# Last stage of an attention and mixture-of-experts kernel: another queue for the weights, eight gather buffers, gathers in pairs, one tile per slot in seven slots

## The chip, the cores and the metric

The kernel runs on one core of a Trainium2 chip. That core has a matrix engine (TensorE, PE), three elementwise engines (VectorE or DVE, ScalarE or ACT, GpSimd or POOL), an engine that only issues transfers (SyncE, SP) and 16 DMA engines that move data between HBM and the on-chip memory. The metric is the device time of one execution in microseconds. Three runs of the kernel before took 1034.3, 1035.74 and 1036.74 us; the median is 1035.74 us.

## The reference

Input x has 32 sequences of 128 tokens and 128 features. The layer is a cross-attention with 16 heads against a context, then a block of causal self-attention and a top-2 mixture of 8 experts:

```python
x = x + _L0_xattn_ref(_layernorm(x), ctx_768, Wq, Wk, Wv, Wo, bo)
# then, on layernorm(x), added to x:
h = layernorm(x, ln1_scale, ln1_shift); x = x + attention(h, wq, wk, wv, wo, bo)
h = layernorm(x, ln2_scale, ln2_shift); x = x + moe_ff(h, gate_w, w1, w2, w3)

# moe_ff: every token goes to its two best experts
topk_scores, topk_idx = jax.lax.top_k(xf @ gate_w, 2)
weight = sum(one_hot(topk_idx, 8) * softmax(topk_scores)[..., None], axis=1)
h = silu(einsum('td,edh->eth', xf, w1)) * einsum('td,edh->eth', xf, w2)
out = einsum('etd,te->td', einsum('eth,ehd->etd', h, w3), weight)
```

There are 4096 tokens, each with 128 features; an expert has w1 and w2 of 128x256 and w3 of 256x128, all float32.

## The kernel before, in words

The 32 sequences form 8 groups of 4. Every engine runs one loop over **slots** s (lines 505, 777, 935, 1373, 1621), and each step of the computation has a fixed slot. There is no scheduler: the order on an engine is the order of the calls in that loop, and engines meet only by semaphores. Slot s handles unit s of cross-attention (up to slot 127) and unit s - 22 of self-attention (up to slot 149). A group's routing (gate scores, the two best experts, a rank for every token) runs in the slots behind its self-attention; for group 7 its last steps are the second normalisation on POOL in slot 152 (`root_2`), the gate in slot 153, the rank in slot 154, the row numbers on DVE in slot 155 (`place_index`) and the scatters on POOL in slots 155 and 156.

The expert work is done on sorted rows. POOL scatters the normalised token rows into a table `srt` in HBM by expert (line 1602, an indirect DMA of 128 rows). The table is cut into **tiles** of 128 rows that belong to one expert. There are three phases, groups 0 to 3, 4 to 6 and 7, with 39, 31 and 15 tiles, 85 in all (tiles 0 to 38, 39 to 69, 70 to 84). Tiles 0 to 17 are worked off early, one in two slots; tiles 18 to 84 are the late ones (`in_tail`), and the change touches these. A late tile passes these steps:

- `load_tile` (SP): read the tile's expert e and row block n from a table into registers (lines 480 and 481), load the 128 rows (line 488, 64 KB) and the expert's weights (line 491, 384 KB). Buffers for 8 tiles (`RING`).
- `turn` (PE, line 748): transpose the rows; `turn_copy` (DVE, line 1351) scales them into `hmt`.
- `up` (PE, line 762): four matmuls, written as x8 in the trace, into the bank `ps_ga` for tile 18, `ps_px` for tile 19 and so on in turn; tanh (ACT, line 832); `gated` (DVE, lines 1339 and 1344).
- `down` (PE, line 772), a copy (ACT, line 838) that waits until the copy four tiles before has been stored, and the store back into `srt` (SP, line 496).

`up_slot` (lines 80 to 92) says in which slot a tile's `up` runs: two tiles per slot from slot 132 on, called the first and the second half of the slot. Tile 39, the first of the second phase, has slot 143; tile 70, the first of the third, slot 159; tile 84, the last, slot 166. A tile is loaded three slots before its `up`, or two at the start of a phase, where SP also waits for the list of tiles and for the phase's scatters.

When all tiles of a phase are stored, POOL gathers the results for each sequence (line 1616): two indirect DMAs, one for each of a token's two experts, into one of two buffers `eg`. Such a pair has slot `gather_slot`, one pair per slot: 145 to 160 for phase 0, 161 to 172 for phase 1, 173 to 176 for phase 2. In the slot after, `combine` on DVE (lines 1366 and 1369) waits for the pair and adds both results, weighted, to the accumulator; one slot later SP stores 64 KB to the output (line 503). With two buffers a gather waits for the combine two pairs before it (line 1614).

Of the kernel before, what the change touches and what calls it, by code (L numbers as in the profile page):

```python
# [20 lines left out]
P = 128  # L21
# [17 lines left out]
HALVES = 2  # L39
BUFS = 3  # L40
RING = 8
EO_RING = 4


# [14 lines left out]
def build(nc, n_groups, phases, x, ctx, Wq, Wk, Wv, Wo, biases, wkq, w_rest, w_moe, out):  # L59
# [21 lines left out]
    for p, gs in enumerate(phases):  # L81
        first_free = max(first_free, UNITS * gs[-1] + (FIRST_TILE if later(gs[-1]) else FIRST_TILE_LAST))
        while len(up_slot) < tile0[p] + tiles_of[p]:
            up_slot.append(first_free)
            up_half.append(0)
            if first_free <= A_END:
                first_free = first_free + 2 if first_free < A_END - 1 else A_END + 1
                continue
            if len(up_slot) < tile0[p] + tiles_of[p]:
                up_slot.append(first_free)  # L90
                up_half.append(1)
            first_free += 1
# [11 lines left out]
    done_at = 0  # L104
    for p, gs in enumerate(phases):
        done_at = max(done_at, up_slot[tile0[p] + tiles_of[p] - 1] + 3)
        for g in gs:
            for b in range(NB):
                gather_slot[NB * g + b] = done_at
                done_at += 1  # L110
    LAST = max(gather_slot.values()) + 3

    def at_slot(s, r):
        g, left = divmod(s - r, UNITS)
# [55 lines left out]
    with es:  # L170
        def sb(name, shape, dt=F32):
            return es.enter_context(nc.sbuf_tensor(name, shape, dt))
# [4 lines left out]
        def sem(name):  # L177
            return es.enter_context(nc.semaphore(name))
# [18 lines left out]
        iota8 = sb("iota8", [P, EXPERTS])  # L197
        iota_t = sb("iota_t", [P, max(tiles_of)])
        mt_hi = sb("mt_hi", [DE, HEADS, P], F32R)
        mt_lo = sb("mt_lo", [DE, HEADS, P], F32R)  # L200
        wv_hi = sb("wv_hi", [DE, HEADS * DH], F32R)
        wv_lo = sb("wv_lo", [DE, HEADS * DH], F32R)
# [97 lines left out]
        um = sb("um", [P, 2 * P])  # L300
        gm = sb("gm", [P, 2, 2, P])
        eo = sb("eo", [P, 2, P])
        eg = sb("eg", [P, 2, 2, P])

        wq_in = at("wq_in", [P, HEADS * DH], F32, k_diag0)
        wk_in = at("wk_in", [DE, HEADS * DH], F32, k_diag0 + 4 * 1024)
# [1 line left out]
        wkt = at("wkt", [P, 8, DE], F32, k_diag0 + 12 * 1024)  # L308
        late_rows = [at(f"late_rows{i}", [P, RING // 2, P], F32, o) for i, o in enumerate((g_hi0, g_lo0))]
        late_wst = [at(f"late_wst{i}", [P, RING // 2, 3, HID], F32, o + 2 * 1024) for i, o in enumerate((g_hi0, g_lo0))]  # L310
        late_eo = at("late_eo", [P, EO_RING, P], F32, hat_hi0)
        wv_in = at("wv_in", [DE, HEADS * DH], F32, q_stk0)
        qkw_in = at("qkw_in", [P, 2, P], F32, q_stk0 + 4 * 1024)
# [76 lines left out]
        gathered, comb0_done, comb_done = [sem(f"gathered{i}") for i in range(2)], sem("comb0_done"), sem("comb_done")  # L390

        block = es.enter_context(nc.Block())

# [2 lines left out]
        def _(sp):  # L396
# [74 lines left out]
            def load_tile(i):  # L471
                p = tile_phase[i]
                if i == tile0[p]:
                    sp.wait_ge(list_step, R3 * (p + 1))
                    for m in range(4):
                        n = sum(HALVES * g + hf <= HALVES * phases[p][-1] + 1 and (HALVES * g + hf) % 4 == m
                                for g in range(NG) for hf in range(HALVES))
                        if n:
                            sp.wait_ge(scattered[m], 64 * n)
                e = sp.value_load(tl[0:1, 0, i:i + 1], min_val=0, max_val=EXPERTS - 1)  # L480
                n = sp.value_load(tl[0:1, 1, i:i + 1], min_val=0, max_val=blocks_of[tile_phase[i]] - 1)
                block_no[i] = n
                prior = i - BUFS if not in_tail[i] else i - RING if i - RING >= T0 else -1
                if i == T0:
                    sp.wait_ge(sa_done, NU)
                if prior >= 0:
                    sp.wait_ge(hmt_done, prior + 1)
                sp.dma_start(rows_of(i), srt[p][bass.ds(n, 1)].rearrange("n p d -> p (n d)")).then_inc(landed(i, "rows")[0], 16)
                if prior >= 0:
                    sp.wait_ge(dn_done, prior + 1)  # L490
                sp.dma_start(wst_of(i).rearrange("p m h -> p (m h)"),
                             w_moe[bass.ds(e, 1)].rearrange("e p h -> p (e h)")).then_inc(landed(i, "weights")[0], 16)
# [4 lines left out]
                    stored(i)[0], 16)  # L497

            def store_out(s):
                for n, t in gather_slot.items():  # L500
                    if t + 2 == s:
                        sp.wait_ge(comb_done, sum(u <= t for u in gather_slot.values()))
                        sp.dma_start(out_v[n // NB][:, n % NB, :], acc[:, n, :]).then_inc(out_stored, 16)

            for s in range(FIRST, LAST + 1):
# [304 lines left out]
        def _(act):  # L810
# [124 lines left out]
            for s in range(FIRST, LAST + 1):  # L935
# [23 lines left out]
        def _(dve):  # L959
# [398 lines left out]
                dve.tensor_copy(eo_of(i), down_bank(i)).then_inc(eo_done, 1)  # L1358

            def combine(s):  # L1360
                for k, (n, t) in enumerate(sorted(gather_slot.items(), key=lambda item: item[1])):
# [4 lines left out]
                    dve.scalar_tensor_tensor(out=acc[:, n, :], in0=eg[:, k % 2, 0, :], scalar=pp[:, 0, n:n + 1],  # L1366
                                             in1=acc[:, n, :], op0=ALU.mult, op1=ALU.add).then_inc(comb0_done, 1)
                    dve.wait_ge(comb0_done, k + 1)
                    dve.scalar_tensor_tensor(out=acc[:, n, :], in0=eg[:, k % 2, 1, :], scalar=pp[:, 1, n:n + 1],  # L1369
                                             in1=acc[:, n, :], op0=ALU.mult, op1=ALU.add).then_inc(comb_done, 1)  # L1370

            weights()
# [82 lines left out]
        def _(pool):  # L1455
# [148 lines left out]
                                                        scattered[(HALVES * g + n) % 4], 16)  # L1604

            def gather(s):
                for k, (n, t) in enumerate(sorted(gather_slot.items(), key=lambda item: item[1])):
                    if t != s:
                        continue
                    p = phase_of[n // NB]  # L1610
                    for i in range(tile0[p] + tiles_of[p] - 4, tile0[p] + tiles_of[p]):
                        pool.wait_ge(*stored(i))
                    if k >= 2:
                        pool.wait_ge(comb_done, k - 1)
                    for i in range(2):
                        pool.indirect_dma_start(eg[:, k % 2, i, :], None, srt_rows[p],  # L1616
                                                bass.IndirectOffsetOnAxis(idx[:, i, n:n + 1], 0)).then_inc(gathered[k % 2], 16)

            tables_once()
            clear_k()  # L1620
# [50 lines left out]
```

## Time and profile before

| | |
|---|---|
| median of three runs | 1035.74 us |
| the profiled execution: its time | 1037.0 us |
| its span, first to last instruction | 1035.2 us |
| busy in the span: PE, DVE, ACT, POOL | 82%, 68%, 60%, 58% |
| mean granted TensorE clock | 0.937 |
| DMA over the span | 102 GB/s on average, 203 to 212 GB/s between about 880 and 985 us |

The shares are averages over stages with different limits. Cross-attention ends at about 780 us; self-attention and late tiles overlap until about 904 us; then tiles, gathers and the last routing are left, and from 1003 us gathers alone. Only what lies behind 780 us is touched by the change, so that stretch is to be read by itself: who waits for whom in it, and where each slot begins. A slot's beginning can be seen in the rows of line 762: from tile 18 on there are two a slot.

### The profile page before, as it was taken

The page shows a single profiled execution, that of the slowest core. Times are in us where ns is not written, and L with a number is a line of the kernel's source. Part 1 is how long each engine was busy: PE and PEld are TensorE (multiplying, and loading weights), DVE is VectorE, ACT ScalarE, POOL GpSimd, SP SyncE. Part 2 cuts the span into 40 slices and gives each one's busy share as a digit, 9 for nine tenths or more (in the row PEclk, how much of TensorE's full clock was granted, in tenths as well). Part 3 has the DMA queues.
Part 4 walks back from the last instruction along what each step waited for, and adds up shares of the span by engine and source line. Part 5 has one row for each costly group of instructions (what it writes and reads, how often), then busy time and mean ns, then how long its engine had stood idle before and what let it go on. Part 6 is the DMA issues. An engine that isn't in the chain of part 4 may idle for free.

```text
span 1035.2 us, 22741 instructions
## 1 busy us (share of the span) xinstructions
PE 851.4 (82%) x6596; PEld 680.3 (66%) x6596; DVE 704.7 (68%) x2028; ACT 617.1 (60%) x2722; POOL 603.5 (58%) x666
## 2 busy tenths in 40 slices
PE   4898898899889979979997999899978677766640
PEld 3677776677667767757775787778757566665540
DVE  4566577777677767767777888687777476766442
ACT  3676677777677767767775777677645344422210
POOL 2257367766857685777667666766384232645345
PEclk8899899999899989999998999899999899988985
DMA  9990300220031013002201241133144555777752
GB/s 290 288 256 1 112 22 9 65 73 17 12 96 49 14 37 92 22 19 63 67 24 47 87 128 53 52 95 114 49 122 150 173 166 166 205 212 203 209 165 61
DMA packets 125641, 105.77 MB, mean 102 GB/s; under 512 B 14736, under 2 KB 112272, under 8 KB 125520
## 3 DMA queue, kind: packets, MB, share of 16 engines
q1 hardware_dynamic: 121424, 95.92, 31.6%
q0 software_dynamic: 4096, 8.40, 2.7%
q8 instruction: 56, 0.92, 0.4%
q14 instruction: 65, 0.53, 0.2%
HBM read 61.68 MB, written 42.60 MB: 101 GB/s over the span
## 4 chain that ended last, share of the span: by engine, by line
PE 44%; DVE 13%; POOL 12%; issue 11%; SPq 8%; ACT 8%; DMA 4%; POOLq 0%; DVEq 0%
PE ps_tt L623 4%; PE ps_tt L596 4%; PE ps_sa L520 4%; PE ps_wo L636 3%; ACT p_a L905 3%; ACT p_b L916 3%; PE ps_sa L522 3%; PE ps_sa L521 3%; PE ps_ob L662 2%; DMA late_rows<-srt 2%; PE ps_oa L649 2%; PE ps_ga L520 2%; POOL srt L1602 2%; DVE pt_b L1063 2%; DVE nmax_a L1039 2%
## 5 line engine op out<-in xcount | busy, mean ns | idle before, releaser
L1526 POOL TENSOR_TENSOR p_a<-p_a,rden_a 128x512 f32<-128x512 f32 x128 | 133.3, 1041 | 214.4 <-DVE rden_a L1069 214.2
L916 ACT ACTIVATE p_b<-ps_sb,nmax_b 128x128 f32<-128x128 f32 x512 | 183.2, 391 | 26.5 <-DVE nmax_b L1046 26.5
L1533 POOL TENSOR_TENSOR p_b<-p_b,rden_b 128x512 f32<-128x512 f32 x128 | 133.3, 1042 | 100.0 <-DVE rden_b L1075 99.7
L905 ACT ACTIVATE p_a<-ps_sa,nmax_a 128x128 f32<-128x128 f32 x512 | 180.7, 370 | 3.4 <-DVE nmax_a L1039 2.9
L895 ACT ACTIVATE v_a<-ps_oa 128x256 f32<-128x256 f32 x128 | 49.2, 385 | 149.3 <-PE ps_oa L522 148.2
L916 ACT ACTIVATION_READ_ACCUMULATOR p_b<-ps_sb,nmax_b 128x1 f32 x512 | 118.4, 231 | 0.0
L1039 DVE TENSOR_REDUCE nmax_a<-ps_sa 128x4 f32<-128x512 f32 x128 | 87.8, 686 | 44.9 <-PE ps_sa L522 43.5
L1081 DVE TENSOR_TENSOR g_lo<-ps_ga,g_hi 128x512 fp32r<-128x512 f32 x128 | 88.1, 688 | 35.3 <-ACT g_hi L924 32.3
L1063 DVE COPY pt_b<-ps_tt 128x512 f32<-128x512 f32 x128 | 88.4, 691 | 28.5 <-PE ps_tt L623 26.4
L905 ACT ACTIVATION_READ_ACCUMULATOR p_a<-ps_sa,nmax_a 128x1 f32 x512 | 107.3, 210 | 0.0
L1055 DVE COPY pt_a<-ps_tt 128x512 f32<-128x512 f32 x128 | 87.8, 686 | 23.2 <-PE ps_tt L596 21.6
L1046 DVE TENSOR_REDUCE nmax_b<-ps_sb 128x4 f32<-128x512 f32 x128 | 87.2, 681 | 14.4 <-PE ps_sb L574 14.3
L1616 POOL DMA_INDIRECT eg<-srt,idx x64 | 61.1, 955 | 56.1 <-DVE acc L1369 36.8
L623 PE MATMUL ps_tt<-ident,p_b 128*128 128x128 f32 x512 | 79.0, 277 | 13.5 <-DVE pt_a L1055 11.0
L924 ACT ACTIVATE g_hi<-ps_ga 128x512 fp32r<-128x512 f32 x128 | 80.8, 631 | 13.2 <-PE ps_ga L522 13.2
L596 PE MATMUL ps_tt<-ident,p_a 128*128 128x128 f32 x512 | 80.6, 281 | 9.7 <-DVE base L1244 8.0
L636 PEld LDWEIGHTS ps_wo<-wo_sb,ot_a 128*128 128x128 f32 x512 | 78.2, 194 | 10.9 <-issue 0.2
L649 PE MATMUL ps_oa<-pt_a,v_a 128*64 128x128 f32 x1024 | 84.6, 286 | 0.1
L1602 POOL DMA_INDIRECT srt<-nrm,idx x64 | 64.7, 1011 | 25.4 <-issue 14.4
L636 PE MATMUL ps_wo<-wo_sb,ot_a 128*128 128x128 f32 x512 | 79.0, 277 | 0.0
L574 PE MATMUL ps_sb<-k_diag,q_stk 128*128 128x512 f32 x128 | 77.1, 603 | 0.0
L623 PEld LDWEIGHTS ps_tt<-ident,p_b 128*128 128x128 f32 x512 | 58.1, 142 | 20.1 <-issue 19.9
(209 smaller groups left out, 2209.0 us busy)
## 6 DMA issues: line engine op xcount, KB each, us to landing
late_wst<-in_w_moe SPq DMA_DIRECT2D x67, 384.0 KB, 3.5
srt<-zeros SPq DMA_DIRECT2D x16, 1024.0 KB, 9.3
kqs<-kq_hi SPq DMA_DIRECT2D x32, 256.0 KB, 2.4
wst<-in_w_moe SPq DMA_DIRECT2D x18, 384.0 KB, 3.2
q_stk<-kqs SPq DMA_DIRECT2D x64, 96.0 KB
k_diag<-kqs SPq DMA_DIRECT2D x128, 48.0 KB
late_rows<-srt SPq DMA_DIRECT2D x67, 64.0 KB, 2.4
srt<-late_eo SPq DMA_DIRECT2D x67, 64.0 KB, 2.8
```

What stands on the lines that cost most here:

```text
L596: mm = pe.transpose(tt[:, tok(h)], p_a[:, u % 2, h, :], ident[:])
L623: mm = pe.transpose(tt[:, tok(h)], p_b[:, w % 2, h, :], ident[:])
L636: mm = pe.matmul(pwo[:, tok(b)], ot_a[:, u % 2, i, :], wo_sb[:, 2 * hq + i, :], start=(u % UNITS == 0 and i == 0), stop=(hq == 3 and i == ...
L649: mm = pe.matmul(oa[r, tok(h // 2)], v_a[:, u % 2, h, :], pt_a[:, h, :], start=True, stop=True)
L905: a = act.activation(p_a[:, u % 2, h, :], sa[:, tok(h)], ACT.Exp, bias=nmax_a[:, u % 2, h:h + 1], accum_out=den_a[:, u % 2, h:h + 1])
L916: a = act.activation(p_b[:, w % 2, h, :], psb[:, tok(h)], ACT.Exp, bias=nmax_b[:, w % 2, h:h + 1], accum_out=den_b[:, w % 2, h:h + 1])
L1039: dve.tensor_reduce(nmax_a[:, u % 2, :], sa[:].rearrange("q (h k) -> q h k", h=Q4), AX, ALU.max, negate=True).then_inc(maxa_done, 1)
L1055: dve.tensor_copy(pt_a[:].rearrange("p h q -> p (h q)"), tt[:]).then_inc(pta_done, 1)
L1063: dve.tensor_copy(pt_b[:].rearrange("p h q -> p (h q)"), tt[:]).then_inc(ptb_done, 1)
L1081: dve.tensor_tensor(g_lo[:, j // Q4 % 2, j % Q4, :], ga[:], f32(g_hi[:, j // Q4 % 2, j % Q4, :]), ALU.subtract).then_inc(gl_done, 1)
L1526: pool.tensor_tensor(p_a[:, u % 2], p_a[:, u % 2], rden_a[:, u % 2, :].unsqueeze(2).to_broadcast([P, Q4, P]), ALU.mult).then_inc(pna_done, 1)
L1533: pool.tensor_tensor(p_b[:, w % 2], p_b[:, w % 2], rden_b[:, w % 2, :].unsqueeze(2).to_broadcast([P, Q4, P]), ALU.mult).then_inc(pnb_done, 1)
```

## The change

Four things, all in the treatment of late tiles. The weights of a late tile are loaded by ACT, at the end of its slot (`late_weights`), with the register read of e and the wait for the tile eight before; SP keeps the row block, the rows and the stores. `eg` has eight buffers, placed over the cross-attention weights `mt_hi`, which the last key matmul has released. From slot 151 on, two pairs are gathered per slot; their combine comes two slots later instead of one, their output store two slots after that. And in slots 151 to 157 there is one tile per slot instead of two, so that tile 69 moves from slot 158 to 161, tile 70 from 159 to 162, and tile 84 from 166 to 169; the first two pairs of phase 2 are gathered in slot 172 instead of 173 and 174, those of phase 1 in slots 164 to 169 instead of 161 to 172.

```diff
+EG_RING = 8
@@ up_slot, up_half
-            if len(up_slot) < tile0[p] + tiles_of[p]:
+            waiting = B_END < first_free < UNITS * (NG - 1) + FIRST_TILE_LAST
+            if not waiting and len(up_slot) < tile0[p] + tiles_of[p]:
                 up_slot.append(first_free)
                 up_half.append(1)
@@ gather_slot
+        turn_no = 0
         for g in gs:
             for b in range(NB):
                 gather_slot[NB * g + b] = done_at
-                done_at += 1
-    LAST = max(gather_slot.values()) + 3
+                turn_no += 1
+                done_at += 1 if done_at <= B_END or turn_no % 2 == 0 else 0
+    LAST = max(gather_slot.values()) + 5
@@ buffers
-        eg = sb("eg", [P, 2, 2, P])
+        eg = at("eg", [P, EG_RING, 2, P], F32, mt_hi0)
@@ SP: load_tile
-                e = sp.value_load(tl[0:1, 0, i:i + 1], min_val=0, max_val=EXPERTS - 1)
...
                 sp.dma_start(rows_of(i), srt[p][bass.ds(n, 1)].rearrange("n p d -> p (n d)")).then_inc(landed(i, "rows")[0], 16)
+                if in_tail[i]:
+                    return
+                e = sp.value_load(tl[0:1, 0, i:i + 1], min_val=0, max_val=EXPERTS - 1)
@@ SP: store_out
-                    if t + 2 == s:
-                        sp.wait_ge(comb_done, sum(u <= t for u in gather_slot.values()))
+                    if t + 4 == s:
+                        sp.wait_ge(comb_done, k + 1)
@@ ACT
+            def late_weights(i):
+                p = tile_phase[i]
+                if i == T0:
+                    act.wait_ge(sa_done, NU)
+                if i == tile0[p] or i == T0:
+                    act.wait_ge(list_step, R3 * (p + 1))
+                e = act.value_load(tl[0:1, 0, i:i + 1], min_val=0, max_val=EXPERTS - 1)
+                if i - RING >= T0:
+                    act.wait_ge(dn_done, i - RING + 1)
+                act.dma_start(wst_of(i).rearrange("p m h -> p (m h)"),
+                              w_moe[bass.ds(e, 1)].rearrange("e p h -> p (e h)")).then_inc(landed(i, "weights")[0], 16)
...
                 top_two(s)
+                for i in tiles_in(load_slot, s):
+                    if in_tail[i]:
+                        late_weights(i)
@@ DVE: combine
-                    if t + 1 != s:
+                    if t + 2 != s:
                         continue
-                    dve.wait_ge(gathered[k % 2], 32 * (k // 2 + 1))
+                    dve.wait_ge(gathered[k % EG_RING], 32 * (k // EG_RING + 1))
@@ POOL: gather
+                    if k == 0:
+                        pool.wait_ge(ga_done, NU)
...
-                    if k >= 2:
-                        pool.wait_ge(comb_done, k - 1)
+                    if k >= EG_RING:
+                        pool.wait_ge(comb_done, k - EG_RING + 1)
```

How the order moves, at the places that the prediction speaks of. SP's queue before, for one late tile of the third phase and what follows (`tl` is the table of tiles, `late_rows` and `late_wst` the buffers for rows and weights):

```order
L480 TENSOR_LOAD tl
L480 ISA x2
L481 TENSOR_LOAD tl
L481 ISA x2
L488 ISA
L488 DMA late_rows_53<-srt 128x128
L491 ISA
L491 DMA late_wst_55<-in_w_moe 128x768
L503 DMA out<-acc 128x128
L496 DMA srt<-late_eo 128x128 x2
```

And SP's queue now, for one tile of the same buffers:

```order
L486 TENSOR_LOAD tl
L486 ISA x2
L493 ISA
L493 DMA late_rows_53<-srt 128x128
L511 DMA out<-acc 128x128 x2
L504 DMA srt<-late_eo 128x128
```

One register read and the weight transfer have left SP; the output stores come two at a time. They stand on ACT now, behind the second tanh of a slot and ahead of the next slot's copy. ACT before, one slot of the third phase (`th` is the tanh, `late_eo` the copy of a tile's result):

```order
L832 ACTIVATE th<-ps_px 128x256
L838 ACTIVATE late_eo<-ps_wo 128x128
L832 ACTIVATE th<-ps_ga 128x256
L838 ACTIVATE late_eo<-ps_wo 128x128
L832 ACTIVATE th<-ps_px 128x256
```

ACT now, one such slot:

```order
L858 ACTIVATE late_eo<-ps_wo 128x128
L840 ACTIVATE th<-ps_ga 128x256
L858 ACTIVATE late_eo<-ps_wo 128x128
L840 ACTIVATE th<-ps_px 128x256
L848 TENSOR_LOAD tl
L848 ISA x2
L851 ISA
L851 DMA late_wst_55<-in_w_moe 128x768
L858 ACTIVATE late_eo<-ps_wo 128x128
L840 ACTIVATE th<-ps_ga 128x256
```

The four rows from the register read to the transfer come twice in most slots (once is left out here). On POOL, the stretch from slot 149 to the end, before (`srt<-nrm` is a scatter, `eg<-srt` a gather, two for a pair):

```order
L1616 DMA eg<-srt,idx 128x128 x6
L1580 TENSOR_TENSOR rs<-ve,half 128x2
L1587 TENSOR_SCALAR nrm<-y,mv,rs 128x128 x2
L1573 TENSOR_TENSOR acc<-y,x_res 128x128
L1616 DMA eg<-srt,idx 128x128 x6
L1602 DMA srt<-nrm,idx 4992x128 x2
L1616 DMA eg<-srt,idx 128x128 x2
L1602 DMA srt<-nrm,idx 4992x128 x2
L1616 DMA eg<-srt,idx 128x128 x42
```

And now:

```order
L1641 DMA eg<-srt,idx 128x128 x8
L1603 TENSOR_TENSOR rs<-ve,half 128x2
L1610 TENSOR_SCALAR nrm<-y,mv,rs 128x128 x2
L1596 TENSOR_TENSOR acc<-y,x_res 128x128
L1641 DMA eg<-srt,idx 128x128 x12
L1625 DMA srt<-nrm,idx 4992x128 x2
L1641 DMA eg<-srt,idx 128x128 x4
L1625 DMA srt<-nrm,idx 4992x128 x2
L1641 DMA eg<-srt,idx 128x128 x32
```

Twelve gathers instead of six stand between the last group's normalisation and its first scatter, and 32 instead of 42 are left behind its second.

## Rows read from the trace of the kernel before

**Rows 1.** Waits, all engines, 780 to 900 us: total us, times, longest.

```profile
PE ps_oa L748 <- DMA late_rows<-srt: 19.9, 12, 6.4
```

**Rows 2.** Waits, all engines, 948 to 1000 us.

```profile
PE ps_oa L748 <- DMA late_rows<-srt: 18.3, 15, 2.1
...
POOL eg L1616 <- DVE acc L1369: 25.9, 9, 4.2
```

**Rows 3.** SP's own waits, 948 to 1000 us.

```profile
SPq L496 <- ACT late_eo L838: 2.6, 5, 0.7
```

**Rows 4.** Chain that ended last, 966 to 985 us: start, us, what.

```profile
969.57 0.27 SPq L480
...
970.12 0.26 SPq L481
...
970.83 0.33 SPq L488
...
971.35 0.33 SPq L491
```

**Rows 5.** Lines 480 and 491, 780 to 1036 us: ns min/median/max.

```profile
L480 SPq TENSOR_LOAD <-tl x63: 264/274/869, 781.2 to 991.5; - x63
...
L491 SPq DMA_DIRECT2D late_wst<-in_w_moe x63: 332/333/1492, 783.3 to 993.5; - x63
```

**Rows 6.** Timeline of PE, line 762 only: tiles 18, 53, 67, 69, 72, 74, 84.

```profile
786.36 1.06 PE L762 MATMUL ps_ga<-hmt,late_wst 128*128 128x128 f32 x8
...
904.51 1.06 PE L762 MATMUL ps_px<-hmt,late_wst 128*128 128x128 f32 x8
...
947.16 1.66 PE L762 MATMUL ps_px<-hmt,late_wst 128*128 128x128 f32 x8
...
950.63 1.13 PE L762 MATMUL ps_px<-hmt,late_wst 128*128 128x128 f32 x8
...
963.29 1.13 PE L762 MATMUL ps_ga<-hmt,late_wst 128*128 128x128 f32 x8
...
967.48 1.06 PE L762 MATMUL ps_ga<-hmt,late_wst 128*128 128x128 f32 x8
...
997.98 1.13 PE L762 MATMUL ps_ga<-hmt,late_wst 128*128 128x128 f32 x8
```

**Rows 7.** Windows: busy us of PE, PEld, DVE, ACT, POOL; clock, DMA share, GB/s.

```profile
862.00:904.00 42.00, 32.84 (x285) 27.86 (x284) 30.91 (x98) 18.85 (x85) 21.51 (x24) 0.99 0.67 193
...
948.00:1000.00 52.00, 33.31 (x230) 29.86 (x228) 25.92 (x71) 11.70 (x36) 19.91 (x21) 0.90 0.70 206
```

**Rows 8.** Page, DMA issues: count, KB each, median us to landing.

```profile
late_wst<-in_w_moe SPq DMA_DIRECT2D x67, 384.0 KB, 3.5
...
late_rows<-srt SPq DMA_DIRECT2D x67, 64.0 KB, 2.4
srt<-late_eo SPq DMA_DIRECT2D x67, 64.0 KB, 2.8
```

**Rows 9.** Timeline of DVE: start, us, what, idle before it.

```profile
899.71 0.35 DVE L1366 SCALAR_TENSOR_TENSOR acc<-eg,pp,acc 128x128 f32<-128x128 f32 x1 [3.35 <-DMA eg<-srt,idx]
```

**Rows 10.** Timeline of POOL, the same columns.

```profile
908.75 0.95 POOL L1616 DMA_INDIRECT eg<-srt,idx  x1 [0.30 <-issue]
...
915.66 0.78 POOL L1580 TENSOR_TENSOR rs<-ve,half 128x2 f32<-128x2 f32 x1 [1.85 <-DVE ve L1162]
...
918.72 1.08 POOL L1616 DMA_INDIRECT eg<-srt,idx  x1 [0.17 <-issue]
...
940.36 1.01 POOL L1602 DMA_INDIRECT srt<-nrm,idx  x1 [7.03 <-DVE idx L1265]
```

**Rows 11.** Timeline of SP at the end: the last two stores of tiles.

```profile
1001.12 1.47 SPq L496 DMA_DIRECT2D srt<-late_eo  x2
```

**Rows 12.** Chain that ended last, 1026 to 1036 us.

```profile
1027.75 2.55 DMA eg<-srt,idx
...
1030.71 0.35 DVE acc L1369
```

More of the change, by code:

```diff
@@ L109, in build @@
                 gather_slot[NB * g + b] = done_at
-                done_at += 1
-    LAST = max(gather_slot.values()) + 3
+                turn_no += 1
+                done_at += 1 if done_at <= B_END or turn_no % 2 == 0 else 0
+    gather_order = sorted(gather_slot.items(), key=lambda item: item[1])
+    LAST = max(gather_slot.values()) + 5
     def at_slot(s, r):
@@ L199, in build @@
         mt_hi = sb("mt_hi", [DE, HEADS, P], F32R)
+        mt_hi0 = nc.sbuf_base - 8 * 1024
         mt_lo = sb("mt_lo", [DE, HEADS, P], F32R)
@@ L389, in build @@
         R3 = 12
-        gathered, comb0_done, comb_done = [sem(f"gathered{i}") for i in range(2)], sem("comb0_done"), sem("comb_done")
+        gathered, comb0_done, comb_done = [sem(f"gathered{i}") for i in range(EG_RING)], sem("comb0_done"), sem("comb_done")
         block = es.enter_context(nc.Block())
@@ L499, in store_out @@
             def store_out(s):
-                for n, t in gather_slot.items():
-                    if t + 2 == s:
-                        sp.wait_ge(comb_done, sum(u <= t for u in gather_slot.values()))
+                for k, (n, t) in enumerate(gather_order):
+                    if t + 4 == s:
+                        sp.wait_ge(comb_done, k + 1)
                         sp.dma_start(out_v[n // NB][:, n % NB, :], acc[:, n, :]).then_inc(out_stored, 16)
@@ L1360, in combine @@
             def combine(s):
-                for k, (n, t) in enumerate(sorted(gather_slot.items(), key=lambda item: item[1])):
-                    if t + 1 != s:
+                for k, (n, t) in enumerate(gather_order):
+                    if t + 2 != s:
                         continue
-                    dve.wait_ge(gathered[k % 2], 32 * (k // 2 + 1))
+                    dve.wait_ge(gathered[k % EG_RING], 32 * (k // EG_RING + 1))
                     dve.wait_ge(acc_done, n + 1)
-                    dve.scalar_tensor_tensor(out=acc[:, n, :], in0=eg[:, k % 2, 0, :], scalar=pp[:, 0, n:n + 1],
+                    dve.scalar_tensor_tensor(out=acc[:, n, :], in0=eg[:, k % EG_RING, 0, :], scalar=pp[:, 0, n:n + 1],
                                              in1=acc[:, n, :], op0=ALU.mult, op1=ALU.add).then_inc(comb0_done, 1)
                     dve.wait_ge(comb0_done, k + 1)
-                    dve.scalar_tensor_tensor(out=acc[:, n, :], in0=eg[:, k % 2, 1, :], scalar=pp[:, 1, n:n + 1],
+                    dve.scalar_tensor_tensor(out=acc[:, n, :], in0=eg[:, k % EG_RING, 1, :], scalar=pp[:, 1, n:n + 1],
                                              in1=acc[:, n, :], op0=ALU.mult, op1=ALU.add).then_inc(comb_done, 1)
@@ L1606, in gather @@
             def gather(s):
-                for k, (n, t) in enumerate(sorted(gather_slot.items(), key=lambda item: item[1])):
+                for k, (n, t) in enumerate(gather_order):
                     if t != s:
@@ L1610, in gather @@
                     p = phase_of[n // NB]
+                    if k == 0:
+                        pool.wait_ge(ga_done, NU)
                     for i in range(tile0[p] + tiles_of[p] - 4, tile0[p] + tiles_of[p]):
                         pool.wait_ge(*stored(i))
-                    if k >= 2:
-                        pool.wait_ge(comb_done, k - 1)
+                    if k >= EG_RING:
+                        pool.wait_ge(comb_done, k - EG_RING + 1)
                     for i in range(2):
-                        pool.indirect_dma_start(eg[:, k % 2, i, :], None, srt_rows[p],
-                                                bass.IndirectOffsetOnAxis(idx[:, i, n:n + 1], 0)).then_inc(gathered[k % 2], 16)
+                        pool.indirect_dma_start(eg[:, k % EG_RING, i, :], None, srt_rows[p],
+                                                bass.IndirectOffsetOnAxis(idx[:, i, n:n + 1], 0)).then_inc(
+                                                    gathered[k % EG_RING], 16)
             tables_once()
```

## Prediction

> **What bounds the kernel now.** First the waits, by stretches of the late stage. From 780 to 900 us the matrix engine waits 19.9 us in all for the rows of a tile [rows 1], from 948 to 1000 us 18.3 us [rows 2]. SP, which issues these rows, hardly waits itself: the largest of its own waits from 948 to 1000 us is 2.6 us in total [rows 3]. So the rows are late because they are issued late. The chain that ended last shows the reason: a tile costs SP 2.1 us, from the register read of line 480 at 969.57 to the end of its weight DMA at 971.68 [rows 4]. With two tiles, two stores and an output store SP needs some 6 us per slot. That is the pace of the kernel: tile 18 starts in slot 132 at 786.36, tile 53 in slot 150 at 904.51, so 6.56 us a slot; tile 69 (slot 158, second half) at 950.63, tile 84 (slot 166, first half) at 997.98, so 5.9 us a slot [rows 6].
>
> The second limit is the gathers. POOL waits 25.9 us from 948 to 1000 us for the combine that frees one of two buffers [rows 2], one pair a slot; so gathers are left over when the tiles are done, and the kernel needs another 37.2 us from the start of tile 84 to the end of the span (1035.2 less 997.98 [rows 6]).
>
> **The change part by part.** I cut the late stage at the starts of tiles and follow SP, ACT, POOL in each piece.
>
> *What SP loses and ACT gains.* From the start of line 480 to that of line 481 is 0.55 us; from the end of the row DMA (970.83 + 0.33) to that of the weight DMA 0.52 us [rows 4]. So 1.1 us of the 2.1 leave SP for each of 67 tiles, and SP needs about 4 us a slot. The trace of before has no DMA issued by ACT. From below I bound it at 0, as it may lie wholly in ACT's idle time; as SP's own price it is 1.1 us; from above, with the longest read (0.87 for 0.27) and the longest issue (1.49 for 0.33) [rows 5], it is 2.9 us. I take 1.1, the nearest row. ACT is busy 18.85 us in the 42 us from 862 to 904, about seven slots, so 2.7 us a slot, and 11.70 in 52 us after 948, 1.3 a slot [rows 7]. With 2.2 us more it has 4.9 and 3.5 us of work: under the slot times below, but closely in the first case. Behind the weights on ACT wait the next slot's copy and exponentials, and for these PE (`down` waits for the copy) and DVE.
>
> *Slots 132 to 150* (118.2 us for 18 slots). The gain can be at most the row waits, 19.9 us, plus the wait of combine for gathers that stand before DVE's other work, such as 3.35 us at 899.71 [rows 9], which now has one slot more to land. I keep a fifth of the row waits, because SP still places keys and queries for self-attention in slots 132 to 142, and take 2 us of the combine: 16 + 2 = **18 us**. That makes 100 us, 5.6 a slot, above ACT's 4.9.
>
> *Slots 150 to 158* (46.1 us, from 904.51 to 950.63). Half the tiles are gone here, so PE, SP and ACT have room, and POOL sets the pace. Back to back, a gather takes 1.25 us (0.95 at 908.75 and 0.30 idle before it), so a pair is 2.5 us; the last group's normalisation with what goes with it takes 3.1 us, from 915.66 to 918.72 [rows 10]. From slot 149 on POOL's queue holds 4 pairs, this normalisation, 6 pairs, a scatter of two DMAs, 2 pairs, another scatter: 14 × 2.5 + 3.1 = 38 us. Before, it idled 7.03 us for the row numbers ahead of the first scatter [rows 10]; now 15 us of gathers cover this. The normalisation may come a microsecond late, behind four pairs in place of three. With 2 us for the landing and combine of the last pairs I take 40 us: **6 us** gained. Against that, 7 tiles are put off.
>
> *Slots 158 to 169* (before, slots 158 to 166 in 47.35 us). Eleven slots in place of eight. SP has 4 us a slot, ACT 3.5. The best pace before, tile 72 to tile 74, is 4.19 us [rows 6]. But the transfers come near: two tiles move 2 × (384 + 64 + 64) KB [rows 8], 1.05 MB, and two pairs of gathers 0.26 MB more. At 206 GB/s the DMA engines were busy 0.70 [rows 7], so full would be 294 GB/s: 3.6 us a slot without and 4.5 with gathers. I take 4.2 for slots 158 to 163, 2.2 more for the four tiles that ACT loads at once in slot 160, and 4.7 for six slots: 21 + 2.2 + 28.2 = 51 us, **4 us** lost. SP's wait for the last scatter goes: tile 70 is loaded in slot 160, four slots behind it.
>
> *From the start of tile 84 to the end* (37.2 us). Phase 1 is stored in slot 163; its 24 gathers take 30 us from about 4.5 us after that slot began, so they end 35 us after it. Tile 84 starts 28 us after it, and its store lands 6.6 us later, as before: the last stores are issued by 1002.59 [rows 11], and a landing takes 1.5 to 4 us (median 2.8 [rows 8]), about 1004.6. Both meet. Then 8 gathers: the last starts 7 × 1.25 = 8.8 us later, lands in 2.55, two combines take 0.7 (to 1031.06), and from there to the end were 4.1 us [rows 12]. 6.6 + 8.8 + 2.55 + 0.7 + 4.1 = 22.8: **14 us** gained.
>
> Sum: -18 - 6 + 4 - 14 = -34 us. The profiled execution took 1037.0 us, 1.8 over its span, so it would take 1003; on the median, 1.3 us lower, 1002.
>
> One rule speaks against all this. The rows show DMA engines 0.70 busy while one queue issues for 2.1 us a tile [rows 4, 7]. The Trainium skill (DMA: Bandwidth & Descriptors, section "Issuing engines are not separate DMA queues") says that transfers started by several engines run on the same 16 DMA engines, and that starting them on more engines saves only issue time, usually small beside the transfer. By that rule nothing would be gained where tiles bind; here the issue time is not small, as the rows show. The case in which it holds is the third rival.
>
> **The rivals.**
>
> *ACT's issue costs about twice SP's* (2.1 us in place of 1.1). For: ACT's register read has to wait its turn, and its work is a chain with PE. Against: SP's median is steady. ACT then has 2.7 + 4.2 = 6.9 us in slots 132 to 150, where the pace was 6.56: the 18 us are gone and 2 to 6 are lost; 5.5 us in slots 158 to 169, 60 us, 13 lost. With -6 and -14 at the ends: about -3, between -10 and +2; on average with partial overlap some 1025.
>
> *Slower: ACT above 2.3 us.* The same place, the point from which it decides is 2.3: 7.3 us in 18 slots costs 13 us, 5.9 in eleven slots 18 us; less 20: +11 us, 1047. Up to the bound of 2.9 it would be +30. Against it: only extremes of SP's rows reach there.
>
> *The DMA engines bind, not the issue.* If rows landed late because of the load (the median landing is 2.4 us [rows 8]), the first piece gains nothing, and 23 tiles after slot 158 at the old 3 us each cost 69 us, 22 more. Then 0 - 6 + 22 - 14 = +2: no change, 1037. Against: the share of 0.67 to 0.70 and a chain that is SP's issues end to end.
>
> *Less in the first piece.* Other chains there (scores, maximum, exponential, normalisation, transposition) may be just behind: only 6 of 18 us come, 1014.
>
> *More.* All waits for rows vanish, 4.2 us hold through the last stage and slots 151 to 157 go by tiles rather than gathers: -48, 988.
>
> **How the numbers follow.** The forecast and its neighbourhood (994 to 1010) 0.50; less in the first piece (1010 to 1020) 0.17; more (under 994) 0.13; ACT at twice the price (1020 to 1033) 0.10; DMA-bound and no change 0.04; slower 0.06. Predicted 1002; the range 985 to 1027 leaves out the far end of "more" (0.04), the upper half of ACT at twice the price (0.05), no change and slower (0.10). About 0.2% is what a measurement of this kernel can tell from no change. Faster by over 0.2%: 0.90; within: 0.02; slower: 0.08, the slower rival and half of the DMA-bound one.
>
> **What would show it.** Right: PE's waits for rows between 780 and 900 us fall under 6 us and SP begins to wait for ACT's copies; ACT's weight issues at 1.0 to 1.3 us each; POOL without idle time over a microsecond from slot 149 to the second scatter; phase 1's 24 gathers 1.25 to 1.4 us apart; 22 to 25 us from the last tile's `up` to the end. Wrong: copies or exponentials on ACT that start late behind its weight loads; rows that land in 4 us or more; a DMA share of 0.85 and more with PE still waiting for rows or weights; DVE waiting for gathers in combine while tiles stand behind it.

## The result, and the profile after

The changed kernel takes 1006.56 us (median of four runs, 1003.55 to 1008.2), the kernel before beside it 1036.24 us: a ratio of 0.9712, 95% interval 0.9683 to 0.974. The forecast was 1002 us. The profiled execution took 1008.2 us, its span is 1006.3 us, 28.9 less than before; the sums below are made against that.

The row waits of the matrix engine fell, from 19.9 us [rows 1] to 5.2 and from 18.3 [rows 2] to 1.7. Waits of the changed kernel (total us, times, longest), 780 to 900 us, ACT's copies among them, which now come late behind ACT's own issues ("issue"):

```profile
ACT late_eo L858 <- issue: 19.3, 9, 4.3
...
PE ps_oa L756 <- DMA late_rows<-srt: 5.2, 4, 2.5
```

SP, which hardly waited before ([rows 3]; 3.7 us for copies from 780 to 900), waits for these copies in the same stretch (SP's own waits):

```profile
SPq L504 <- ACT late_eo L858: 32.8, 20, 6.3
```

From 945 to 1006 us, where [rows 2] had POOL wait for DVE's combine, the combine is no longer what POOL waits for, but one other wait is longer:

```profile
POOL eg L1641 <- DMA srt<-late_eo: 28.3, 1, 28.3
...
PE ps_oa L756 <- DMA late_rows<-srt: 1.7, 1, 1.7
```

ACT's side of [rows 5] (ns min/median/max), then the landings of [rows 8] (us, last column):

```profile
L848 ACTq TENSOR_LOAD <-tl x63: 273/278/594, 781.2 to 970.1; - x63
...
L851 ACTq DMA_DIRECT2D late_wst<-in_w_moe x63: 344/345/383, 782.1 to 970.8; - x63
```

```profile
late_wst<-in_w_moe ACTq DMA_DIRECT2D x67, 384.0 KB, 4.2
...
late_rows<-srt SPq DMA_DIRECT2D x67, 64.0 KB, 3.7
srt<-late_eo SPq DMA_DIRECT2D x67, 64.0 KB, 3.0
```

A read and an issue are as dear on ACT as they were on SP: from issue to issue it is 1.06 us in the chain that ended last (start, us, what), 1.1 in [rows 4].

```profile
966.55 0.34 ACTq L851
...
967.61 0.34 ACTq L851
```

The starts of tiles on PE (start, us busy), tiles 18, 53, 62, 69, 72 and 84, for [rows 6]:

```profile
784.70 1.89 PE L770 MATMUL ps_ga<-hmt,late_wst 128*128 128x128 f32 x8
...
891.12 1.06 PE L770 MATMUL ps_px<-hmt,late_wst 128*128 128x128 f32 x8
...
927.74 2.04 PE L770 MATMUL ps_ga<-hmt,late_wst 128*128 128x128 f32 x8
...
947.55 1.06 PE L770 MATMUL ps_px<-hmt,late_wst 128*128 128x128 f32 x8
...
953.22 1.06 PE L770 MATMUL ps_ga<-hmt,late_wst 128*128 128x128 f32 x8
...
978.19 1.06 PE L770 MATMUL ps_ga<-hmt,late_wst 128*128 128x128 f32 x8
```

Against the cuts of the prediction: tile 18 starts 1.7 us earlier, which no run ties to the change (over all kernels here it starts between 783.0 and 786.4); slots 132 to 150 take 106.4 us (118.2 before: 11.7 gained, 18 forecast); slots 150 to 158 take 36.6 (46.1: 9.5 gained, 6 forecast); from slot 158 to tile 84 50.5 (47.4: 3.1 lost, 4 forecast); from there to the end 28.1 (37.2: 9.1 gained, 14 forecast). The clock does not explain the first two gains: TensorE's mean granted clock (1 is full speed) was 0.94 in slots 132 to 150 before and after, and 0.89 before, 0.82 after in slots 150 to 158.

A shorter account is read on POOL. The timeline before, at the first gather of phase 1, and three rows of the changed kernel, the last scatter, the first gather of phase 1 and the last gather of all:

```profile
970.87 0.95 POOL L1616 DMA_INDIRECT eg<-srt,idx  x1 [3.36 <-DMA srt<-late_eo]
```

```profile
930.78 0.98 POOL L1625 DMA_INDIRECT srt<-nrm,idx  x1 [0.31 <-issue]
...
960.01 0.97 POOL L1641 DMA_INDIRECT eg<-srt,idx  x1 [28.25 <-DMA srt<-late_eo]
...
998.89 0.94 POOL L1641 DMA_INDIRECT eg<-srt,idx  x1 [0.30 <-issue]
```

POOL is done with everything at 931.8, stands idle for 28.25 us until the results of phase 1 are stored, and then issues 32 gathers without a gap, 31 × 1.254 = 38.9 us, to 7.4 us before the end. So the end is the first gather of phase 1 plus 46.3 us. Before it was that gather plus 64.3 us (970.87 to 1035.2). Of the 28.9 us, 18.0 come from closer gathers and 10.9 from an earlier start of them. Behind 960 us nothing else counted: the last eight gathers, those of phase 2, begin 7 × 1.25 us ahead of the last, at 990.1, 12 us after the start of tile 84, and POOL has no wait before them.

### The profile page after: what moved, and what is told of

The parts are those of the page before. It is cut to its first block, busy times and chain, and to the rows that moved or that the text cites. A ratio compares the mean times of both kernels' runs of the same rounds, so it can differ in the third digit from the quotient of the medians.

```text
span 1006.3 us, 22744 instructions
## 1 busy us (share of the span) xinstructions
PE 847.0 (84%) x6596; PEld 678.7 (67%) x6596; DVE 707.3 (70%) x2028; ACT 614.6 (61%) x2722; POOL 602.8 (60%) x666
## 4 chain that ended last, share of the span: by engine, by line
PE 48%; POOL 14%; DVE 14%; issue 11%; ACT 9%; DMA 2%; ACTq 1%; SPq 0%; POOLq 0%; DVEq 0%
POOL eg L1641 4%; PE ps_sa L528 4%; PE ps_tt L631 4%; PE ps_tt L604 4%; PE ps_wo L644 3%; ACT p_a L925 3%; ACT p_b L936 3%; PE ps_px L770 3%; PE ps_sa L530 3%; PE ps_sa L529 3%; PE ps_ob L670 2%; POOL srt L1625 2%; PE ps_oa L657 2%; PE ps_ga L528 2%; DVE nmax_a L1062 2%
## 5 line engine op out<-in xcount | busy, mean ns | idle before, releaser
L1104 DVE TENSOR_TENSOR g_lo<-ps_ga,g_hi 128x512 fp32r<-128x512 f32 x128 | 88.1, 688 | 36.6 <-ACT g_hi L944 33.1
L1086 DVE COPY pt_b<-ps_tt 128x512 f32<-128x512 f32 x128 | 88.4, 690 | 27.8 <-PE ps_tt L631 25.4
```

Of the source, the lines that this page charges most:

```text
L1086: dve.tensor_copy(pt_b[:].rearrange("p h q -> p (h q)"), tt[:]).then_inc(ptb_done, 1)
L1104: dve.tensor_tensor(g_lo[:, j // Q4 % 2, j % Q4, :], ga[:], f32(g_hi[:, j // Q4 % 2, j % Q4, :]), ALU.subtract).then_inc(gl_done, 1)
```

## The experiments

In the table: the ratio to before; us from tile 18 to tile 53 (slots 132 to 150); us from tile 70 to tile 84; the start of the first gather of phase 1, and from there to the end of the span. Tiles are read from PE's timeline as above. The times in the last four columns are those of one profiled execution each, which lies up to 4.5 us from its kernel's median (e1: 1011.6 for 1007.14).

| kernel | ratio (95%) | 18 to 53 | 70 to 84 | first gather | to the end |
|---|---|---|---|---|---|
| before | 1 | 118.2 | 40.1 | 970.9 | 64.3 |
| changed | 0.9712 (0.9683 to 0.974) | 106.4 | 29.2 | 960.0 | 46.3 |
| e1 weights on ACT alone | 0.9693 (0.9677 to 0.9709) | 113.5 | 27.7 | 953.6 | 56.2 |
| e2 weights on SP | 0.9918 (0.9872 to 0.9963) | 117.2 | 40.0 | 980.5 | 46.4 |
| e3 two tiles per slot | 0.9581 (0.9563 to 0.9599) | 106.8 | 27.1 | 950.1 | 46.2 |
| e4 old gathers | 0.9839 (0.982 to 0.9858) | 113.7 | 27.7 | 961.9 | 54.3 |
| e5 copy first | 0.9805 (0.9766 to 0.9844) | 115.5 | 27.0 | 965.5 | 46.2 |
| e6 two tiles, copy first | 0.9709 (0.9676 to 0.9741) | 115.4 | 27.2 | 959.3 | 46.4 |
| e7 double read | 0.9824 (0.9783 to 0.9865) | 110.3 | 35.3 | 968.7 | 46.4 |
| e8 dense pairs, two buffers | 0.9841 (0.9806 to 0.9876) | 113.8 | 33.7 | 963.9 | 58.4 |
| e9 single pairs, eight buffers | 0.9582 (0.9557 to 0.9606) | 105.5 | 26.8 | 944.8 | 46.3 |
| e10 copy first from slot 150 | 0.9648 (0.9615 to 0.9682) | 108.8 | 27.8 | 954.4 | 46.5 |
| e11 e10, weights split | 0.9687 (0.9659 to 0.9715) | 112.8 | 29.3 | 957.0 | 46.3 |
| e12 no weight loads | 0.958 (0.9538 to 0.9623) | 99.6 | 26.5 | 947.4 | 46.3 |

**e1, weights on ACT alone.** The kernel before with `late_weights`, nothing else of the change:

```diff
                 top_two(s)
+                for i in tiles_in(load_slot, s):
+                    if in_tail[i]:
+                        late_weights(i)
```

> Of the change only one part: ScalarE issues the weights of the late tiles; gathers, their two buffers and the two tiles per slot stay as before. Theory (two gains that stand apart: SP's relief shortens the slots with tiles, the gathers set the end): slots 132 to 150 gain the 11.7 us that the whole change gains there, the slots after 158 run at some 4.2 to 5 us in place of 5.9, but the pairs of gathers still wait for the combine, so at most half of that comes through at the end: 1015 to 1022 us. Rival 1 (the gain is the gathers' alone): 1033 to 1037. Rival 2 (nearly all the gain is SP's relief): 1010 or less.

1007.14 us: as fast as the whole change, so the second rival came nearest. But not in slots 132 to 150: there it gains 4.6 us of 11.7. DVE shows a reason (timeline, start, us, idle before it): it waits in the combine for a pair that was gathered one slot before, with tiles behind it, as in [rows 9]. From 780 to 900 us such waits are 4.4 us in all, of 7.1 that are missing; the changed kernel has none there.

```profile
891.43 0.35 DVE L1383 SCALAR_TENSOR_TENSOR acc<-eg,pp,acc 128x128 f32<-128x128 f32 x1 [4.04 <-DMA eg<-srt,idx]
```

**e2, weights on SP.** The changed kernel without the early return in `load_tile` and without `late_weights`.

> The whole change but for one part: the weights of the late tiles go back to SP's queue. Theory: the 11.7 us of slots 132 to 150 are lost, and slots 158 to 169 run at 5 to 5.9 us in place of 4.2 to 4.6; as the gathers of the last phase start only when the tile before last group's end is stored, 5 to 8 us of that come through at the end: 1022 to 1030. Rival 1 (gathers alone gain): 1007 to 1010. Rival 2 (with eleven tile slots after 158 at SP's pace nothing is left of the gain): 1036 or more.

1028.7 us, as the theory had it: some 21 us (0.9918 less 0.9712; e2's own interval is 9 us wide) hang on the queue when the other three parts are there. The waits from 780 to 900 us are those of [rows 1], and POOL idles still longer:

```profile
PE ps_oa L754 <- DMA late_rows<-srt: 20.2, 11, 5.6
```

```profile
980.54 0.97 POOL L1636 DMA_INDIRECT eg<-srt,idx  x1 [37.24 <-DMA srt<-late_eo]
```

**e3, two tiles per slot.**

```diff
-            if not waiting and len(up_slot) < tile0[p] + tiles_of[p]:
+            if len(up_slot) < tile0[p] + tiles_of[p]:
```

> The whole change but for one part: slots 151 to 157 take two tiles each again, as before, in place of one. Theory (POOL sets the end: in the changed kernel it stands idle 28 us, from 931.8 to 960.0, until the tiles of phase 1 are stored, and then gathers without a break to the end): phase 1 is stored some four slots earlier, its gathers start earlier, and the one-tile slots cost more than they gain: 992 to 1000 us. Rival (the one-tile slots let the last routing run sooner, and that is worth more than the seven tiles put off): 1010 to 1018.

995.54 us, as the theory had it. Tile 69, the last of phase 1, starts 11 us earlier, its gathers 9.9 us. PE and POOL of this kernel:

```profile
936.57 1.06 PE L769 MATMUL ps_px<-hmt,late_wst 128*128 128x128 f32 x8
...
943.36 1.92 PE L769 MATMUL ps_ga<-hmt,late_wst 128*128 128x128 f32 x8
```

```profile
950.09 0.97 POOL L1640 DMA_INDIRECT eg<-srt,idx  x1 [15.19 <-DMA srt<-late_eo]
...
988.87 0.94 POOL L1640 DMA_INDIRECT eg<-srt,idx  x1 [0.30 <-issue]
```

One tile per slot in seven slots is a loss of 1.3%.

**e4, old gathers.** `EG_RING = 2`, one pair per slot, combine one slot later; the rest of the change stays.

> The whole change but for one part: two buffers of gathered rows and one pair of gathers per slot, as before; weights on ScalarE and one tile per slot stay. Theory: gathers of phase 1 run one pair per slot of 4.2 us in place of two pairs, and 16 pairs are left to run one by one, each behind the combine of the pair two before it, some 3.5 to 4 us each in place of 2.5: 1018 to 1030 us. Rival (the end is set by the tiles, not by the gathers): 1006 to 1009.

1021.24 us: the theory. 54.3 us from the first gather of phase 1, and again 113.7 us in slots 132 to 150.

**e5, copy first.** The issues behind the next slot's copy of a down result:

```diff
                 for i in downs_in(s - 1, 1):
                     late_copy(i)
+                for i in tiles_in(load_slot, s - 1):
+                    if in_tail[i]:
+                        late_weights(i)
```

> The changed kernel with the two weight issues of a slot put behind the copy of the down result in the next slot's program of ScalarE, so that they no longer stand between tanh and that copy. Theory (the 4.22 us of a slot after 158 are a ring: down, two issues of 1.05 us on ScalarE, copy, next down): slots there shrink to 3.4 to 3.8 us, slots 132 to 150 by 2 to 5 us in all, phase 1 is stored 4 to 8 us earlier, and POOL, which gathers without a break from there on, ends as much earlier: 998 to 1003 us. Rival 1 (transfers bind these slots, share 0.74): slots stay at 4.2 us and the time at 1005 to 1008. Rival 2 (the issues now delay exponentials and tanh by as much): 1005 to 1010.

1014.73 us: the theory fell, and it is worse than either rival said. The ring that I had read from these rows of the changed kernel (ACT, SP and PE timelines: two issues, the copy that waits behind them, its store, and the next `down`, which waits for the copy) is there,

```profile
953.85 1.41 ACTq L851 DMA_DIRECT2D late_wst<-in_w_moe  x2
...
955.36 0.28 ACT L858 ACTIVATE late_eo<-ps_wo 128x128 f32<-128x128 f32 x1 [2.11 <-issue]
```

```profile
955.66 1.50 SPq L504 DMA_DIRECT2D srt<-late_eo  x2
```

```profile
955.78 0.68 PE L780 MATMUL ps_wo<-late_wst,gm 128*128 128x128 f32 x4 [1.40 <-ACT late_eo L858]
```

and opening it gave 2.2 us from tile 70 to 84, where the end waits for gathers and not for tiles. In slots 132 to 150, where the exponentials of self-attention now stand behind the issues, it cost 9.0 us. ACT's waits there, 780 to 900 us (the two rows of `p_b`, the exponentials, have no counterpart in the changed kernel):

```profile
ACT late_eo L858 <- PE ps_wo L780: 17.0, 18, 2.1
ACT p_b L936 <- PE ps_tt L631: 11.9, 6, 2.3
...
ACT p_b L936 <- issue: 8.2, 3, 4.3
```

**e6, both.**

> Two tiles per slot from 151 on and the weight issues behind the copy, both together. Theory (the two are separate: the first took 11 us off, the second takes the ring apart; POOL still stands 15.2 us idle before the gathers of phase 1, which is all that can be had): 987 to 993 us. Rival (with two tiles per slot the slots are bound by something else than the ring, and the second does nothing): 994 to 998.

1007.38 us, missed by both. The gain of e3 and the loss of e5 added up would be a ratio of 0.9674; measured is 0.9709, so the two together are a little worse than their sum.

**e7, double read.**

```diff
+                act.value_load(tl[0:1, 0, i:i + 1], min_val=0, max_val=EXPERTS - 1)
                 e = act.value_load(tl[0:1, 0, i:i + 1], min_val=0, max_val=EXPERTS - 1)
```

> The changed kernel with the register read ahead of each weight issue on ScalarE made twice, to price an issue there: a read takes 0.28 us and some 0.3 us around it. Theory (the issue stands in the ring of a slot): 0.3 to 0.55 us more per tile, so 0.6 to 1.1 us per two-tile slot, 3 to 5 us until phase 1 is stored behind slot 158, and as much again from slots 132 to 150: 1010 to 1018 us. Rival (the issue lies in idle time of ScalarE): 1005 to 1008.

1016.99 us: the theory. One read more per tile (its line, ns min/median/max),

```profile
L849 ACTq TENSOR_LOAD <-tl x63: 272/279/512, 782.3 to 983.8; - x63
```

makes slots 132 to 150 3.9 us longer and tiles 70 to 84 6.1 us; the first gather comes 8.7 us later and the end of the span 8.8. ACT's issue is in the path, though ACT is busy only 48.6 us of 107.

```profile
784.00:891.00 107.00, 90.78 (x743) 77.69 (x744) 79.94 (x244) 48.61 (x223) 43.43 (x48) 0.94 0.64 199
...
928.00:978.00 50.00, 36.99 (x280) 34.74 (x280) 29.18 (x78) 12.99 (x42) 16.66 (x18) 0.93 0.74 235
```

(Windows of the changed kernel, columns as in [rows 7].)

**e8, dense pairs with two buffers.** e3 with `EG_RING = 2` and the combine one slot behind.

> Two tiles per slot from 151 on, weights on ScalarE, and gathers in dense pairs (two per slot, from 151 on), but with only two buffers, so that each pair waits for the combine of the pair two before it, and the combine stands one slot behind the gather. Against the same kernel with eight buffers (ratio to before 0.958) this shows what the buffers are worth beside the order. Theory (the order is what counts: with an empty DVE two pairs go round in some 5.3 us, landing 2.3 and combine 0.7 included, in place of 5.0; beside tiles DVE is late by 1 to 2 us a slot): 998 to 1003 us. Rival (the buffers are what counts, as the gathers must run ahead of the combine): 1006 to 1012, the time with single pairs and two buffers.

1021.18 us, some 26 more than e3 and 14 more than single pairs with two buffers (e1): worse than both said. With the second pair in the same slot, POOL waits for a combine that DVE reaches a slot later:

```profile
963.92 0.97 POOL L1640 DMA_INDIRECT eg<-srt,idx  x1 [15.21 <-DMA srt<-late_eo]
...
974.53 0.94 POOL L1640 DMA_INDIRECT eg<-srt,idx  x1 [5.86 <-DVE acc L1391]
```

**e9, single pairs with eight buffers.** e3 with one pair per slot:

```diff
-                done_at += 1 if done_at <= B_END or turn_no % 2 == 0 else 0
+                done_at += 1
```

> Two tiles per slot from 151 on, weights on ScalarE, eight buffers of gathered rows, but one pair of gathers per slot as before the change. It is the fourth of four: single pairs with two buffers stood at 0.969 of before, dense pairs with two buffers at 0.984, dense pairs with eight at 0.958. Theory (the buffers alone let POOL run ahead of the combine, since POOL is stopped by nothing but the buffers and the stores, and a slot number alone stops no engine; the order of the pairs only says where in DVE's queue the combine stands): POOL gathers phase 1 without a break from 950 on, only the combines and output stores come late, by the pairs left after the last tile, which DVE takes at 0.7 us each: 0.958 to 0.962, 992 to 997 us. Rival (the dense order is what counts): 0.967 to 0.970, 1002 to 1006 us.

992.87 us, ratio 0.9582: the theory. Dense pairs are worth nothing; POOL runs as far ahead as buffers allow whatever slot a pair has. POOL of this kernel, the first gather of phase 1 and the last of all:

```profile
944.75 1.02 POOL L1640 DMA_INDIRECT eg<-srt,idx  x1 [4.95 <-DMA srt<-late_eo]
...
983.54 0.94 POOL L1640 DMA_INDIRECT eg<-srt,idx  x1 [0.30 <-issue]
```

With e3 this is the best version that does all the work: weights on ACT, eight buffers, two tiles per slot. So the four parts can be told apart: the queue alone takes off 3.1% (e1), eight buffers on top of it 1.1% (e1 to e9), dense pairs nothing (e9 to e3), and the one-tile slots put 1.3% back (e3 to the changed kernel).

**e10, copy first from slot 150 on.** e3 with the edit of e5 only where `s - 1 >= B_END - 1`.

> Two tiles per slot from 151 on, and the weight issues behind the copy only in slots without self-attention exponentials on ScalarE (from 150 on); up to there they stay at the end of the slot. Theory (behind the copy they lengthened slots 132 to 150 by 7 to 9 us, since the exponentials of the next unit stood behind them, but shortened the slots after 158 from 4.1 to 3.75 us): the first loss is avoided and the second gain kept, phase 1 is stored 2 to 4 us earlier than with two tiles alone: 0.954 to 0.957, 989 to 992 us. Rival (the last store of phase 1 waits for something else, the rows of phase 2's first tile): 0.957 to 0.960.

1000.77 us: slower than e3, past the rival too. Slots 132 to 150 are nearly kept (108.8 for 106.8), 70 to 84 gains nothing (27.8 for 27.1), and the first gather comes 4.3 us later. The traces show the wait that the rival named, though its time was too low. On PE, tile 69's `down` stands behind the turns of tiles 70 and 71, the first of phase 2, and these wait for rows that SP loads only behind the last scatter. The last scatter (POOL) and the two turns (PE) in e3:

```profile
933.92 0.98 POOL L1624 DMA_INDIRECT srt<-nrm,idx  x1 [0.30 <-issue]
```

```profile
939.78 0.33 PE L755 MATMUL ps_oa<-ident,late_rows 128*128 128x128 f32 x1 [2.15 <-DMA late_rows<-srt]
...
942.24 0.47 PE L755 MATMUL ps_oa<-ident,late_rows 128*128 128x128 f32 x1 [0.41 <-DMA late_rows<-srt]
```

And in e10:

```profile
937.16 0.98 POOL L1627 DMA_INDIRECT srt<-nrm,idx  x1 [0.30 <-issue]
```

```profile
943.48 0.34 PE L755 MATMUL ps_oa<-ident,late_rows 128*128 128x128 f32 x1 [3.38 <-DMA late_rows<-srt]
...
946.17 0.47 PE L755 MATMUL ps_oa<-ident,late_rows 128*128 128x128 f32 x1 [1.91 <-DMA late_rows<-srt]
```

The scatter is 3.2 us later, the turns 3.7 and 3.9, tile 69's `down` 3.9 (949.21 for 945.26) and the first gather 4.3. Why the last routing came later was not separated.

**e11, weights split.** e10 with even tiles' weights on SP up to slot 148.

> As the run with the issues behind the copy from slot 150 on, and up to there SP issues the weights of the even tiles and ScalarE those of the odd ones. Theory (in slots 132 to 150 the whole change gained 11.7 us of the row waits' 19.9 because the issue, 2.1 us a slot, now stands on ScalarE ahead of the exponentials; with one tile each SP needs some 5 us a slot and ScalarE 3.8): slots 132 to 150 take 101 to 104 us in place of 105 to 107, and the end moves as much: 0.949 to 0.953. Rival (SP at 5 us a slot brings the waits for rows back): 0.957 to 0.965.

1004.27 us: slots 132 to 150 take 112.8 us, and PE waits 12.3 us for rows there. The theory fell, and the ratio lies beyond the rival's range as well; one weight a slot more is enough to make SP late.

**e12, no weight loads.**

```diff
+                if i - RING >= T0:
+                    return
                 e = act.value_load(tl[0:1, 0, i:i + 1], min_val=0, max_val=EXPERTS - 1)
-                if i - RING >= T0:
-                    act.wait_ge(dn_done, i - RING + 1)
```

So from the ninth late tile on read, wait, issue and transfer are left out; PE's wait for weights asks for the first load of a buffer only.

> The changed kernel without the weight loads of the late tiles from the ninth late tile on (they compute with the weights that lie in the buffers), so that neither the issue on ScalarE nor the transfer of 384 KB a tile is left: it shows what the rest of a slot needs. Theory (of the 18 us forecast for slots 132 to 150 the missing 6 went to other chains, self-attention's from scores over maximum and exponentials, the list of tiles on DVE, and keys and queries on SP, which had stood just behind the rows): slots 132 to 150 still take 101 to 105 us in place of 106.4, and slots after 158 3.2 to 3.5 us in place of 4.2. Rival (the issue on ScalarE ahead of the exponentials took them): 94 to 99 us in slots 132 to 150.

Slots 132 to 150 take 99.6 us, between the theory's 101 and the rival's 99. So with no weights to load 18.6 us are gained there (118.2 less 99.6), and of these the weights, issue or transfer, keep 6.8 in the changed kernel:

```profile
783.75 1.06 PE L770 MATMUL ps_ga<-hmt,late_wst 128*128 128x128 f32 x8
...
883.36 1.06 PE L770 MATMUL ps_px<-hmt,late_wst 128*128 128x128 f32 x8
```

Tiles 70 to 84 take 26.5 us, 3.8 a slot; my 3.2 to 3.5 was too low, so other chains stand close behind the ring. This kernel leaves out transfer and issue together; e7, which adds issue alone, says that the issue is at least a part.

## Why the prediction was near, point by point

**SP as the bound, and its relief: right.** Row waits fell from 19.9 to 5.2 us ("under 6"), SP began to wait for copies, ACT's issue costs 1.06 us. The rivals of a dear issue on ACT and of bound transfers (share 0.64 and 0.74) are out. One of the signs that I had named for being wrong showed all the same: ACT's copies start late behind its weight loads, 19.3 us from 780 to 900. The Trainium skill (DMA: Bandwidth & Descriptors, section "Issuing engines are not separate DMA queues") calls what is saved by another issuing engine usually small beside the transfer. Here it is not small: with e2 beside the changed kernel, the queue alone is worth 2% of the whole kernel.

**Slots 132 to 150, 18 forecast, 11.7 measured: the term of the sum that failed.** Two steps of it were off, in opposite directions. "Keep a fifth of the row waits", 16 us, took waits of PE that vanish for time gained; ACT's issue was costed at nothing because its work, 4.9 us, was under the slot's 5.6. A sum of busy times was the wrong test: the issue stands on ACT ahead of the copy and the exponentials, and both are waited for: one more read cost 3.9 us here (e7), issues ahead of the exponentials 9.0 (e5), and without the weights 6.8 us less are needed (e12). "Take 2 us of the combine" was too little: kernels with two buffers take 113.5 to 113.8 us here (e1, e4, e8), with eight and the same queue 105.5 to 106.8 (changed, e3, e9), so some 7 us. The queue without the buffers gives 4.6 (e1), the buffers without the queue 1.0 (e2), both 11.7: each wait hides behind the other.

**Slots 150 to 158, 6 forecast, 9.5 measured.** The mechanism held: POOL had no idle time over a microsecond to the second scatter. The last normalisation came 3 us late, not one (DVE's input to it, then POOL's first step of it, timelines):

```profile
900.37 0.17 DVE L1185 TENSOR_SCALAR ve<-mv 128x2 f32<-128x2 f32 x1
```

```profile
903.43 0.75 POOL L1603 TENSOR_TENSOR rs<-ve,half 128x2 f32<-128x2 f32 x1
```

But I priced the one-tile slots by POOL, as though POOL set the end of the stage. They lost 1.3% (e3): the last store of phase 1, on which the end hangs, moved with tile 69.

**Slots 158 to 169, 51 forecast, 50.5 measured.** The size was right by luck, the reason only half. Not the transfers set 4.2 us a slot but the ring over ACT (e5: 27.0 for 29.2; e12 without transfers: 26.5).

**From tile 84 to the end, 22.8 forecast, 28.1 measured.** "Both meet" failed. The store of phase 1 had landed 6.8 us into slot 163 (953.22 to 960.01), not 4.5, since tile 69's copy stands behind two issues on ACT and its store behind the copy; and six slots to tile 84 took 25.0 us, not 28.2. So gathers were left when the tiles were done (the last store was issued by 982.7, the 24 gathers of phase 1 ran to 990.1), and these set the end alone. Had I followed POOL from there (first gather plus 32 × 1.25 plus the tail of 7.4), the one-tile slots would have shown as a loss at once: they put the last store of phase 1 off by three slots, while POOL idles.

**The sum, -34 forecast, -28.9 measured.** It came this near by luck in part: two terms promised 6.3 and 4.9 us too much, two promised 3.5 and 0.9 too little, and 1.7 us ahead of tile 18 were not forecast.

Two slips, which move no term: tile 69 is not in the second half of slot 158 before, it is the first and only tile there. And the waits of POOL and SP in [rows 2] and [rows 3], 25.9 and 2.6 us, are those of a later stretch, such as 950 to 1003 us; from 948 to 1000 they are 25.4 and 1.7.

What stays open: why the last routing ends 3.2 us later in e10 than in e3, which chain sets the 3.8 us a slot of e12, and how its 6.8 us divide between issue and transfer.

## What to carry to other kernels

Ask which engine runs without a gap to the end, and from when: here end = first gather of phase 1 + 46.3 us in ten kernels with eight buffers, and every part of the change was worth what it did to that start or that length. A wait that vanishes is only an upper bound of what its removal gains, since a second one (here the combine) can stand close behind; test a moved issue by what is queued behind it on its new engine, not by that engine's busy share. An order of slots stops no engine that only semaphores stop: buffers let it run ahead, the order alone can hurt (e8).

## What the runs showed of the hardware, not expected

A register read with the issue of a transfer at an address from a register costs the same on ACT as on SP: 1.06 and 1.1 us. Gathers from POOL went out every 1.26 us from 960 to 979 us, with tiles beside them (256 GB/s in all from 960 to 978), and every 1.25 us from there to 999, with hardly any tiles (107 GB/s): their pace did not depend on the other transfers. With two queues loading, rows landed later, a median of 3.7 us for 2.4 and weights 4.2 for 3.5, and PE's row waits fell all the same.
